# A nine-phase graph network on one core: gathers signalled in parts, four source arrays instead of eight, a node stage with two buffers

**Profiler page.** How to read it: one execution, slowest core, us unless ns; L and a number is a source line. 1 busy time by engine, 2 the same in 40 slices (tenths; PEclk the granted TensorE clock), 3 DMA queues, 4 the chain that set the end, 5 groups by cost and what they waited for, 6 DMA issues and landing times. The chain is left out here.

```text
span 25218.3 us, 143427 instructions
## 1 busy us (share of the span) xinstructions
PE 2068.0 (8%) x10124; PEld 1662.2 (7%) x10124; DVE 8876.1 (35%) x31525; ACT 930.5 (4%) x1379; POOL 18546.2 (74%) x18343
## 2 busy tenths in 40 slices
PE   2002000000100021111111200010010010001001
PEld 2001000000100021111111200000010010001001
DVE  5332222222222356666666422222233322332333
ACT  0000000000000011111111000000000000000000
POOL 4777777777777778888888477777767767776775
PEclk9999999999999965555555555555555555555555
DMA  3222222222222145455555322222212212221221
GB/s 130 52 52 52 79 79 77 71 78 79 57 52 52 44 115 104 103 102 104 103 102 104 119 52 52 51 51 52 52 48 52 52 46 52 52 52 44 52 52 42
DMA packets 1143023, 1743.23 MB, mean 69 GB/s; under 512 B 390041, under 2 KB 609059, under 8 KB 1142800
## 3 DMA queue, kind: packets, MB, share of 16 engines
q0 software_dynamic: 763520, 710.75, 17.5%
q1 hardware_dynamic: 379456, 1032.02, 11.3%
HBM read 868.05 MB, written 876.33 MB: 69 GB/s over the span
## 5 line engine op out<-in xcount | busy, mean ns | idle before, releaser
L464 POOL DMA_INDIRECT rows<-table,idx x14112 | 13427.5, 951 | 4915.6 <-issue 4915.6
L1179 DVE SCALAR_TENSOR_TENSOR rows<-rows,mask_g 128x64 f32<-128x64 f32 x14112 | 4021.8, 285 | 9324.2 <-DMA rows<-table,idx 7547.1
L513 POOL DMA_INDIRECT by_src<-big,add_idx x1568 | 2525.8, 1611 | 493.7 <-issue 476.4
L499 POOL DMA_INDIRECT rows<-table_s,idx x1568 | 1512.8, 965 | 478.5 <-issue 456.1
L1171 DVE TENSOR_TENSOR rows<-rows,edge_w 128x896 f32<-128x896 f32 x336 | 367.0, 1092 | 3361.2 <-DMA rows<-table,idx 3361.2
L656 PE MATMUL ps_last<-rows,chain 128*128 128x64 f32 x18 | 6.1, 445 | 16042.0 <-DVEq L1192 16042.0
L488 POOL DMA_INDIRECT agg<-partial,nidx x882 | 865.7, 982 | 289.6 <-issue 245.5
L769 PE MATMUL ps_main<-big,own 128*128 128x128 f32 x3136 | 727.7, 426 | 4263.1 <-ACT big L911 4263.1
L656 PEld LDWEIGHTS ps_last<-rows,chain 128*128 128x128 f32 x18 | 4.5, 312 | 16043.5 <-DVEq L1192 16043.5
L769 PEld LDWEIGHTS ps_main<-big,own 128*128 128x128 f32 x3136 | 679.3, 329 | 4311.6 <-issue 4311.6
L825 ACT COPY carry_rows<-ps_last 128x64 f32<-128x64 f32 x9 | 1.9, 213 | 18062.0 <-PE ps_last L656 18062.0
(11 more groups left out here) (186 smaller groups left out, 4706.3 us busy)
## 6 DMA issues: line engine op xcount, KB each, us to landing
partial<-rows SPq DMA_DIRECT2D x1008, 448.0 KB, 2.5
rows<-table,idx POOLq DMA_INDIRECT x14112, 2.5
fill_t<-zeros SPq DMA_DIRECT2D x224, 448.0 KB, 3.3
big<-sorted_src_row SPq DMA_DIRECT2D x196, 512.0 KB
big<-fill_t SPq DMA_DIRECT2D x196, 512.0 KB
partial<-own SPq DMA_DIRECT2D x196, 512.0 KB, 2.8
by_src<-zeros SPq DMA_DIRECT2D x112, 448.0 KB, 5.1
big<-by_src SPq DMA_DIRECT2D x112, 448.0 KB
```

Source lines behind the costliest of these rows:

```text
L464: pool.indirect_dma_start(out=rows[:, s, u * F:(u + 1) * F], out_offset=None, in_=table, in_offset=bass.IndirectOffsetOnAxis(ap=idx[:, s, ...
L499: pool.indirect_dma_start(out=rows_s[:, h, u * H:(u + 1) * H], out_offset=None, in_=table_s, in_offset=bass.IndirectOffsetOnAxis(ap=idx1[: ...
L513: pool.indirect_dma_start(out=by_src[u], out_offset=bass.IndirectOffsetOnAxis(ap=add_idx[:, h, u:u + 1], axis=0), in_=merged[:, h, u * H:( ...
L1179: step.up(nc.vector.scalar_tensor_tensor(rows[:, s, u * F:(u + 1) * F], before, mask_g[:, s, u:u + 1], rows[:, s, u * F:(u + 1) * F], ALU. ...
```

**Old kernel.**

| what | value |
|---|---|
| time, median of three | 25185.66 us |
| the profiled execution: its own time / its span | 25220.11 us / 25218.3 us |
| busy: POOL / DVE / PE / ACT | 18546.2 / 8876.1 / 2068.0 / 930.5 us |
| gathers of the nine phases (L464, POOL) | 14112, 13427.5 us busy, 951 ns each |
| layer 1: gathers (L499) / accumulations (L513) | 1568 each, mean 965 / 1611 ns |
| POOL idle before L513, put down to issue | 476.4 us |
| POOL idle before the carries (L475), waiting for the stores | 95.4 us in 8 phases |
| POOL idle before the node gathers of layer 1 (L577), waiting for DVE L1515 | 155.6 us |

**Computes.**

```python
# layers 0, 2, 3: one phase for each of
agg = segment_sum(x[src] * weight, dst, n)

# layer 1
t_emb = silu(t[:, None] * Wt + bt)
h     = silu(concat(x[row], x[col]) @ W1 + t_emb + b1)
out   = h @ W2 + b2                       # 128 columns
update = concat(out[:, :64], out[:, 64:])
idx    = concat(row, col)
x = layernorm(x + segment_sum(update, idx, n))
```

**Patch.** Each buffer of a phase gets four semaphores, for its first 7, next 4, next 2 and last gather, and VectorE waits for each part as it comes to it (and multiplies by the weights part by part). The sum by source goes into four arrays; column u waits for column u - 4 of its group; a semaphore signal is put behind each wait. The arrays are cleared in phase 3 instead of at the start. The node stage of layer 1 has two buffers for the parts and for their sums, sums the next chunk ahead of the present one's update, and takes the degree x b2 terms from the projection stage, which now adds them to `x_cur`. Two additions on VectorE in the edge loop are written as scalar_tensor_tensor with a factor of 1.

```diff
+K1 = 4
+PARTS = [7, 4, 2, 1]
+PART_OF = [q for q, n in enumerate(PARTS) for _ in range(n)]
-        by_src = [... for u in range(U1)]
+        by_src = [... for u in range(K1)]
-        rows_in = [sem("rows_in%d" % s) for s in range(S)]
+        rows_in = [[sem("rows_in%d_%d" % (s, q)) for q in range(len(PARTS))] for s in range(S)]
...
# SyncE
-                sp.wait_ge(added, 16 * U1 * G1)
-                with sp.Fori(0, NC) as c:
-                    sp.wait_ge(parts_free, c + 1)
-                    for u in range(U1):
-                        sp.dma_start(parts_s[:, u, :], by_src_v[u][:, at]).then_inc(parts_in, 16)
+                for u in range(K1):
+                    sp.wait_ge(added[u], 16 * U1 // K1 * G1)
+                with sp.Fori(0, CTURNS) as i:
+                    for h in range(2):
+                        c = i * 2 + h
+                        sp.wait_ge(parts_free, c + 1)
+                        for u in range(K1):
+                            sp.dma_start(both_parts[:, h, u, :], by_src_v[u][:, ...]).then_inc(parts_in[h], 16)
-            with sp.Fori(0, NC) as c:
-                for a in by_src_v:
-                    sp.dma_start(a[:, bass.ds(c * (C * H), C * H)], zeros[:, 0:C * H]).then_inc(zeroed, 16)
+                        if k == 3 and q % 2:
+                            sp.dma_start(by_src_v[q // 2][:, bass.ds(i * (C * H), C * H)], zeros[:, 0:C * H]).then_inc(zeroed, 16)
...
# GpSimd
-                            ).then_inc(rows_in[s], 16)
+                            ).then_inc(rows_in[s][PART_OF[u]], 16)
...
                     if begun:
-                        pool.wait_ge(added, m * (16 * U1))
+                        for u in range(K1):
+                            pool.wait_ge(added[u], m * (16 * U1 // K1))
+                            pool.sem_inc(pool_go, 1)
                         pool.sem_inc(added_free, 1)
                     for u in range(U1):
+                        if u >= K1:
+                            pool.wait_ge(added[u - K1], m * (16 * U1 // K1) + 16)
+                            pool.sem_inc(pool_go, 1)
                         pool.indirect_dma_start(
-                            out=by_src[u], ...
+                            out=by_src[u % K1], ...
-                        ).then_inc(added, 16)
+                        ).then_inc(added[u % K1], 16)
...
# TensorE, node stage
-                            for half in range(2):
-                                part = part_sums[:, (half * C + c) * H:(half * C + c + 1) * H]
-                                pe.matmul(ps_main[:, c // 4, at], part, ident[:], start=half == 0, stop=half == 1)
+                            pe.transpose(ps_main[:, c // 4, at], part_sums[:, h, 0, c * H:(c + 1) * H], ident[:])
...
# VectorE, phases
-                        v.wait_ge(rows_in[s], (i + TURNS * k) * (16 * U) + 16 * U)
-                        if weighted:
-                            step.up(tt(fresh, fresh, weight, ALU.mult))
                         for u in range(U):
+                            q = PART_OF[u]
+                            if u == 0 or PART_OF[u - 1] != q:
+                                n_in = PARTS[q]
+                                v.wait_ge(rows_in[s][q], (i + TURNS * k) * (16 * n_in) + 16 * n_in)
+                                v.sem_inc(v_go, 1)
+                                if weighted:
+                                    step.up(tt(fresh, fresh, weight, ALU.mult))
...
# VectorE, projection stage of layer 1 (take_sources)
+                    step.up(tt(split(agg[:, 0]), spread(W["eb2"][0][:, 0:F]), per_node(deg_src, c * C), ALU.mult))
+                    step.up(tt(split(agg[:, 1]), spread(W["eb2"][0][:, F:2 * F]), per_node(deg_dst, c * C), ALU.mult))
+                    step.up(tt(chunk, chunk, agg[:, 0], ALU.add))
+                    step.up(tt(chunk, chunk, agg[:, 1], ALU.add))
...
# VectorE, edge loop of layer 1 (and the same for arg)
-                            ins = tt(rows_s[...], rows_s[...], rows_t[...], ALU.add)
+                            ins = nc.vector.scalar_tensor_tensor(rows_s[...], rows_s[...], 1.0, rows_t[...], ALU.mult, ALU.add)
...
# VectorE, node stage
+                def sum_parts(c, h, turn, begun=True):
+                    v.wait_ge(parts_in[h], turn * (16 * K1) + 16 * K1)
+                    if begun:
+                        v.wait_ge(sd_turned, c)
+                    step.up(tt(part_sums[:, h], both_parts[:, h, 0:2], both_parts[:, h, 2:4], ALU.add))
+                    v.sem_inc(parts_free, 1)
+                    tt(part_sums[:, h, 0], part_sums[:, h, 0], part_sums[:, h, 1], ALU.add).then_inc(parts_summed, 1)
+                def add_updates(c, h):
+                    v.wait_ge(sd_turned, c + 2)
+                    nc.vector.tensor_copy(nidx[:, h], node_idx[...]).then_inc(nidx1_ready, 1)
+                    v.wait_ge(o1_done, c + 1)
+                    tt(x_cur[:, chunk], ps_out[:, h, 0:C * F], x_cur[:, chunk], ALU.add).then_inc(o1_taken, 1)
+                    center(c)
+                sum_parts(0, 0, 0, begun=False)
+                with v.Fori(0, CTURNS - 1) as i:
+                    sum_parts(i * 2 + 1, 1, i)
+                    add_updates(i * 2, 0)
+                    sum_parts(i * 2 + 2, 0, i + 1)
+                    add_updates(i * 2 + 1, 1)
```

More of the change, by code:

```diff
@@ L48 @@
 assert U % 2 == 0
+assert sum(PARTS) == U
 assert BN_PARTS * BN_LEN == N and BN_LEN <= 512
 assert NC * C == J and NC % 2 == 0 and G % S == 0 and S % 2 == 0 and G1 % 2 == 0 and G1 * U1 == T and PAD_NODE >= N
+assert U1 % K1 == 0 and G == NC * 2 * S and K1 == S
 assert ZW * G * len(ZERO_PHASES) == T * H and ZW <= C * H
@@ L101, in gnn_program @@
         partial1_v = partial1[0:EPAD, :].rearrange("(p t) f -> p (t f)", p=P)
-        by_src = [nc.dram_tensor("by_src%d" % u, (NPAD, H), F32).ap() for u in range(U1)]
+        by_src = [nc.dram_tensor("by_src%d" % u, (NPAD, H), F32).ap() for u in range(K1)]
         by_src_v = [a.rearrange("(p j) f -> p (j f)", p=P) for a in by_src]
@@ L195, in gnn_program @@
         scratch = own[:, 2 * W1G + 2 * W1G:2 * W1G + 3 * W1G]
[L196 to L200, removed]
+        both_parts = big[:, 0:2 * K1 * C * H].rearrange("p (h k c) -> p h k c", h=2, k=K1)
+        part_sums = rows_flat[:, 0:4 * C * H].rearrange("p (h k c) -> p h k c", h=2, k=2)
+        agg1 = big[:, 2 * K1 * C * H:(2 * K1 + 2) * C * H].rearrange("p (h c) -> p h c", h=2)
+        dT = big[:, (2 * K1 + 2) * C * H:(2 * K1 + 3) * C * H]
         new_s = big[:, 2 * W1G:2 * W1G + 2 * C * H].rearrange("p (h c) -> p h c", h=2)
@@ L281, in gnn_program @@
         stored1 = [sem("stored1_0"), sem("stored1_1")]
-        added, added_free = sem("added"), sem("added_free")
+        added, added_free = [sem("added%d" % u) for u in range(K1)], sem("added_free")
         carry1_turned, carry1_in, carry1_added = sem("carry1_turned"), sem("carry1_in"), sem("carry1_added")
-        nidx1_ready, parts_in, parts_free = sem("nidx1_ready"), sem("parts_in"), sem("parts_free")
+        nidx1_ready, parts_in, parts_free = sem("nidx1_ready"), [sem("parts_in0"), sem("parts_in1")], sem("parts_free")
         agg1_in = [sem("agg1_in0"), sem("agg1_in1")]
@@ L287, in gnn_program @@
         parts_summed = sem("parts_summed")
-        tmp_sum = sem("tmp_sum")
         block = ctx.enter_context(nc.Block())
@@ L396, in layer1 @@
                     sp.wait_ge(stored1[h], TURNS1 * 16 + 16)
-                sp.wait_ge(added, 16 * U1 * G1)
-                with sp.Fori(0, NC) as c:
-                    at = bass.ds(c * (C * H), C * H)
-                    sp.wait_ge(parts_free, c + 1)
-                    for u in range(U1):
-                        sp.dma_start(parts_s[:, u, :], by_src_v[u][:, at]).then_inc(parts_in, 16)
-            with sp.Fori(0, NC) as c:
-                for a in by_src_v:
-                    sp.dma_start(a[:, bass.ds(c * (C * H), C * H)], zeros[:, 0:C * H]).then_inc(zeroed, 16)
+                for u in range(K1):
[5 more added lines that the diff above has]
+                        for u in range(K1):
+                            sp.dma_start(both_parts[:, h, u, :], by_src_v[u][:, bass.ds(c * (C * H), C * H)]).then_inc(parts_in[h], 16)
             for k in range(PHASES):
@@ L413, in _ @@
                 store_table(k)
[L414 to L418, removed]
+                each = 2 * S
+                with sp.Fori(0, G // each) as i:
+                    for q in range(each):
+                        n = i * each + q
+                        s = q % S
+                        sp.wait_ge(summed, n + (G * k + S + 1))
+                        sp.dma_start(partial_v[:, bass.ds(n * (U * F), U * F)], rows[:, s]).then_inc(stored[s], 16)
                         if k in ZERO_PHASES:
-                            sp.dma_start(fill_v[:, bass.ds((i * S + s + ZERO_PHASES.index(k) * G) * ZW, ZW)],
+                            sp.dma_start(fill_v[:, bass.ds((n + ZERO_PHASES.index(k) * G) * ZW, ZW)],
```

(79 more changed lines are left out.)

**After the run.** Change in run time: -1.1%.

The kernel takes 24896.57 us (median of four runs, 24892.75 to 24899.13) against 25185.6 us before: ratio 0.9885, 95% interval 0.9874 to 0.9896, 289 us less. Which chip made the first runs is not on record; it is called the first chip. The traced execution of before lasted 25220 us, 34 us over its median on the first chip and near what before takes on chip C. The packets of the indirect transfers took 17.5% of the span of the 16 DMA engines in it, 17.8% in the trace of after from chip C and 15.2% in the first one. So the trace of before is best set beside that of after from chip C.

What follows compares the result with a forecast made beforehand. Nearly everywhere the edges are walked, GpSimd's stream of indirect transfers was taken to set the pace. Sum: 25185.7 - 50 (layer ends) - 165 (node stage) - 15 (edge loop), about 24955 us, range 24880 to 25040.

Steps and rivals of the forecast that it cites:

- The node stage: Layer 1's node stage: chunks of about 11.5 us instead of 24.0, saving 165 us after some 10 us for drain.
- The ends of the phases: After each layer's last gather: only the last addition stays behind it, saving 5.6 us a layer, about 50 us over nine.
- The edge loop: Layer 1's edge loop: the other form of two VectorE additions may spare GpSimd delay, at most 20 us, 15 summed.
- The new waits in a group: Layer 1's edge loop: eight additions a group wait for the one four earlier, issued over 7 us before; no wait expected.
- the strongest way to the other side: Layer 1's groups: waits don't overlap, each pays a 2.6 us landing, 510 us in all, giving 25480 us; slower 0.04.
- The step that failed: Edge walks: GpSimd sets the pace while VectorE waits, so signals in parts can't speed its stream; no saving counted there.

Runs made afterwards that it cites:

- chip C: Chip of a later set of runs: the unchanged kernel after took 24918.03 us against 25209.42 us for before, ratio 0.9883.

**Why the prediction fell 58 us short of the gain.**

The main cause of the gain is layer 1's node stage: from the end of its edge loop to the first gather of phase 4 it took 377.0 us before and 208 to 211 us with the change, 166 to 169 of some 290 us. With only the order of sums and updates put back, four arrays kept, it took 304.8 us beside 208.4 us on the same chip, so 96 us are the overlap and 72 us the halved arrays and the moved degree terms.

Point by point:

- The node stage was to save 165 us, by chunks of 11.5 us in place of 24.0. It saved 166 to 169, with chunks of 12.25 us. The size held, the arithmetic less so: the 14 transposes take 3.2 us (13961.34 to 13964.53), not 14 times a duration, 5.9 us, as durations overlap on TensorE, one of 0.42 us starting each 0.21 us. Nor do TensorE and ScalarE alone close the loop: the node gathers do in part, and GpSimd waited seven times, 25 us in all, for their index copy, which now stands behind the next chunk's sum on VectorE (copied at 13969.30, 4.8 us after the transposes had ended). VectorE's additions, now run beside the 98 node gathers, lengthened these by another 13.6 us in all over 0.944 us each (1.4 us with the sums and updates back in order). So the size came out in part by luck: transposes counted too long stood in for waits left out of the sum.
- The ends of the phases were to lose 13 x 0.43 = 5.6 us each, 50 us in all. They lost 54 us: 106.9 to 52.8. The chain is 5.9 us and now mostly runs while the last gathers are under way; with one signal for all 14 put back they were 106.7 us.
- The edge loop was to lose up to 20 us, 15 in the sum. It lost 14, of which about 13 are accumulations that take 1603 ns in place of 1611. What did that, the other form of VectorE's two additions or the four arrays with their waits, was not tried.
- The new waits in a group were to cost nothing, and the strongest way to the other side was that each group pays a landing of 2.6 us, 510 us in all. The idle time in front of the accumulations is 493.6 us against 493.7.
- The step that failed is the sentence that signals in parts can't speed the stream of gathers, as VectorE only waits there. The nine streams lost 66 us between the traces (17723.9 to 17657.5), and with the parts alone undone they were 53 us longer than with them on the same chip (17711.8 against 17658.9). VectorE is off the path, but its chain of additions lengthens the gathers that GpSimd issues under it, in the mean from 0.944 to between 0.958 and 0.976 us; with 13 of 14 additions left out all take 0.943 to 0.944. An unbroken chain of 5.9 us touches four gathers in a row. Parts of 7, 4, 2 and 1 leave pauses between them in which GpSimd's gathers run at full pace; parts of 10, 3 and 1 leave none in the six phases without weights, and the streams were 39 us longer.

The sum of what the traces show is 166 + 54 + 14 + 66 = 300 us, 289 to 291 between the medians. The stream's term, 53 to 66 us and absent from the forecast, is what lies between that and the 230 us that were predicted.

The Trainium skill has a rule for this in "SBUF — State Buffer", section "Who interferes with whom": a VectorE instruction with two inputs in SBUF contends with a GpSimd instruction that reads SBUF, since the second input comes through a read interface that the two share. The trace agrees: each addition reads two `rows` operands in SBUF, each gather reads its indices there, and the gathers under a chain of 14 are 0.014 to 0.032 us longer in the mean. That it is the index reads that wait was inferred, not isolated.

**What to carry to other kernels.**

When one engine issues transfers without a pause, look at its instruction's duration by place, not only at who waits for whom: here an engine with time to spare held up the bounding one by some 0.03 us on four gathers of each group, and breaking its work into parts gave back 53 us. Signals in parts pay at the end of every phase (13 of 14 chained additions leave the path, 54 us over nine phases), and pay in between only where the parts leave real pauses: 10, 3, 1 gave nearly the same ends as 7, 4, 2, 1 and kept only a quarter of the stream's gain, all of it in the three phases where a multiplication breaks the chain. A stage in which engines take turns on one chunk gains from running one sum ahead, 96 us of 168 here.

**What the runs showed of the hardware.**

A gather that begins under one long addition waits for its end. In the node stage a gather began at 13977.14 while VectorE added 1792 elements a partition from 13976.31 to 13978.33; it took 2.00 us and ended at 13979.14, 0.81 us after the addition, where a free one takes 0.94. The 29 gathers of that trace that began 0.18 us or more into a two-input instruction of VectorE of more than 1 us in the node stages all ended 0.81 to 0.82 us behind its end; one that began 0.01 us into it took 0.94.

The short additions of the phases do the same. With one signal for 14 gathers, phase 3 has 248 gathers over 0.955 us; 243 of them ended 0.81 to 0.82 us behind the addition of 0.28 us under which they began, and 244 had begun 0.08 to 0.16 us into it. The 83 that began at another moment of an addition took at most 0.947. So a gather waits for one addition, 0.03 us in the mean, and a chain counts by the gathers that begin under it; the one already under way when the chain begins is not lengthened (0.943).

Three sets of runs took 25185.6, 25209.4 and 25216.8 us for the kernel before (medians; the second and third on two chips, the first on one that is not on record), and two of them 24896.6 and 24918.0 us for the kernel after. In the slower trace of after the streams are 14 us longer, nearly all in phases 1 to 5, and 1124 gathers took 0.955 us or more, 832 in the other; what these took over 0.944 us is 43 us in all against 29. A difference of traces from two sets can so hold some 20 us that are not the change's.
